# A Vision Transformer block on one core: attention in 32-row quadrants, a tile loop of six passes, layer norms from square sums, and the first gate ahead of the last Exp

## The chip, the core and the metric

The kernel runs on one core of one Trainium2 chip. The metric is the device time of one execution in microseconds (us), so lower is better. A core has five engines that each run their own program and meet at semaphores: PE (TensorE, matrix products and transposes), DVE (VectorE), ACT (ScalarE), POOL (GpSimd) and SP (SyncE, which here only issues transfers). PE's results land in PSUM, which has eight banks of 128 partitions by 512 floats; everything else stays in SBUF, 128 partitions wide.

## The reference

Inputs are 64 images of 3 x 64 x 64. Each gives 16 patches of 768 values, so there are 1024 tokens; D = 192, 12 heads of 16, a feed-forward width of 512.

```python
h = layernorm(patches @ W.T + b) * ln_w + ln_b                      # tokens
# attention
x = layernorm(h) * w + b
q, k, v = split(x @ Wqkv + bqkv);  q, k = elu(q) + 1, elu(k) + 1
params = silu(h @ Wb1) @ Wb2                                        # 5 per head
gate = sigmoid(tanh(sig(p0) * sig(p2) * cos(pi * (tanh(p1) - tanh(p3)))) * temp)
kv = cumsum(k outer v * (1 + gate));  z = cumsum(k)                 # over the 16 tokens of an image
out = layernorm(q . kv / q . z) per head                            # mn_w, mn_b
h = layernorm(h + out @ Wproj + bproj)
# feed-forward, weights rounded to -1, 0, 1 and activations to 8 bits
y = silu(gate) * up, with gate, up = quant(rmsnorm(h)) @ Q(w_in).T
h = layernorm(h + quant(rmsnorm(y)) @ Q(w_out).T)
```

## The kernel before

**Tiles and stages.** The 1024 tokens are 8 tiles of 128 tokens (tile = 8 images of 16 tokens). Every engine's program is written out by hand in the order in which it runs; a call such as `features(i - 2)` inside `for i in range(...)` means that in pass i the engine does that step for tile i - 2. There is no scheduler: an instruction that waits on a semaphore holds back everything behind it on its engine.

- **Front loop** (10 passes): PE turns the patches (`x_turn`, L976) and embeds them (`embed`, L1020, 12 matmuls in a pass), DVE and POOL do the token layer norm (`h_stats`, L623; `token_norm`, L618; POOL `token_rstd`, `h_rstd`, `token_affine`), PE turns the normed tile (`h_turn`) and makes q, k, v (`qkv`, L1044/L1045), ACT takes the Exp (`qkv_evac`, L353) and DVE the elu features (`features`, L632/L634). The weights of the feed-forward are scaled, rounded and clipped in between: absolute sums on DVE (`weight_sum`), a mean (`weight_mean`), rounding on ACT, clipping on DVE in two steps (`ternary_a`, `ternary_b`). `fold_mn` (DVE, pass 4) prepares the projection; its product with `mnb_mat` (PE, L1108/L1109) stands in pass 5 behind `qkv(3)`.
- **Transition**: the gates of tiles 0 to 3 and 4 to 7 (`gate_hidden`, L1056; `gate_tables`, a Silu on ACT, L371; `gate_products`, L1063; `gate_params`; `gate_sin`; `gate_end`; DVE `gate_a`, `gate_b`, `gate_c`), and the turning of the rounded weights (`turn_win`, `turn_wout`). All Exp stand ahead of the first Silu, so ACT loads its tables twice in the whole program.
- **Tile loop** (19 passes, DEPTH = 11): in pass i tile i starts and tile i - 11 ends. Attention of a tile: q and k are turned on PE (`turn_q`, `turn_k`, three 128 x 128 each), q is copied by ACT into a block layout (`q_evac`, 4 copies), k by DVE; `scores` are three matmuls of 128 x 512 (L1167), one for four heads, masked by DVE (`mask_scores`, L752, 128 x 512 each) to the causal blocks of the 16-token images; `attend` (L1186, 12 products, one for each head; the trace shows 24 records) gives the outputs with heads on partitions, `o_evac` and `turn_o` bring tokens back to partitions. Then the head norm (`o_square`, `head_var`, POOL `head_rstd`, `head_norm`), `turn_an`, `an_evac` (L437), `project` (L1219/L1220), and the residual (`attn_add`) with a layer norm by BATCH_NORM_STATS and _AGGREGATE. The feed-forward: `quant_in`, `turn_xq`, `xq_evac`, `ffn_gate` (L1240/L1241), `ffn_up`, `swish` (ACT, L458), `swiglu` (DVE, L860), `mid_square` (ACT, L462), `gain_mid` (POOL, L278), `max_mid`, three small scale steps, `quant_mid` (ACT, L468), `turn_z`, `z_evac`, `ffn_out`, `last_add`, a layer norm again (`last_norm`, L893), and the output transfer on SP's queue.

PSUM banks are reused by hand: in the loop banks 0 and 1 hold scores, 4 and 5 turned tiles, 2 and 3 gate and up, 6 attention and projection, 7 turned outputs.

## Time and profile before

| | |
|---|---|
| median of 2 runs | 166.28 us (165.64 to 166.93) |
| the profiled execution's own time | 161.22 us |
| its span in the trace | 158.8 us |
| PE busy | 132.3 us, 83% of the span, 782 instructions |
| DVE busy | 120.1 us, 76%, 392 instructions |
| ACT busy | 85.1 us, 54%, 179 instructions |
| POOL busy | 83.1 us, 52%, 116 instructions |

The span runs from the first to the last event of the profiled execution; 2.4 us of its own time lie around it. That execution is 5.1 us (3%) shorter than the median of the two runs, so sums of durations are made against 161.22 and carried to the median as a ratio. Busy shares are means over stages with different limits. The stages lie, by the start of PE's attention on a tile and by what the lines do, at about 0 to 62.7 us (front), 62.7 to 80.2 (transition), 80.2 to 126.5 (loop with attention) and 126.5 to 156.7 (drain: the feed-forward of the last four tiles).

### The profile page before, as it was taken

To read this page: it belongs to the slowest core of one execution; us is meant where nothing else is said; L and a number is where in the kernel's file an instruction comes from. 1 tells how busy PE (TensorE), PEld (TensorE's weight loads), DVE (VectorE), ACT (ScalarE), POOL (GpSimd) and SP (SyncE) were. 2 spreads that over 40 slices of the span, in tenths; PEclk is the share of its full clock that TensorE was granted. 3 is DMA by queue.
4 is the path that set the end of the run, shared out by engine and by line. 5 is a ranking of instruction groups with operands and counts; after the bars stand their busy time and mean duration, and the time that the engine had idled before them with its cause. 6 is when DMAs were issued, how large, how long until landed. Compare 5 with 4: busy or idle time off the path is not lost.

```text
span 158.8 us, 2697 instructions
## 1 busy us (share of the span) xinstructions
PE 132.3 (83%) x782; PEld 83.8 (53%) x782; DVE 120.1 (76%) x392; ACT 85.1 (54%) x179; POOL 83.1 (52%) x116
## 2 busy tenths in 40 slices
PE   0497999889999979898997999999999986866260
PEld 0356367778888844555554555445555543433140
DVE  2126379877987788983774798987999979898962
ACT  3115201756226352288717567487788678589720
POOL 7300018757777646990005246265754967576631
PEclk9999999999999999999999999999999999999955
DMA  4999428600000000000000000000000000000021
GB/s 107 226 321 319 155 59 274 157 0 0 0 2 4 0 0 0 0 2 0 0 4 0 2 0 4 0 0 0 4 0 2 4 2 0 0 27 25 25 74 50
DMA packets 6111, 7.34 MB, mean 46 GB/s; under 512 B 1745, under 2 KB 4593, under 8 KB 6098
## 3 DMA queue, kind: packets, MB, share of 16 engines
q1 hardware_dynamic: 5778, 6.69, 13.3%
q0 software_dynamic: 96, 0.20, 0.9%
q10 hardware_dynamic: 224, 0.30, 0.8%
q8 instruction: 6, 0.10, 0.2%
q14 instruction: 7, 0.06, 0.1%
HBM read 6.39 MB, written 0.79 MB: 45 GB/s over the span
## 4 chain that ended last, share of the span: by engine, by line
PE 39%; DVE 33%; issue 8%; ACT 7%; DMA 6%; POOL 3%; SPq 1%; POOLq 0%; DVEq 0%; ACTq 0%
PE ps L1167 12%; DMA x_in<-in_x_dram 6%; PE ps L1186 3%; PE ps L1220 3%; POOL st L241 2%; DVE qk L634 2%; ACT xT L414 2%; PE ps L976 2%; PE ps L1219 2%; DVE wabs L643 2%; DVE e_qk L632 2%; PE ps L1199 2%; DVE st L612 2%; DVE y L893 2%; PE ps L1129 1%
## 5 line engine op out<-in xcount | busy, mean ns | idle before, releaser
L265 POOL TENSOR_TENSOR RO<-VO,neg_half 128x12 f32<-128x12 f32 x8 | 18.4, 2298 | 24.9 <-DVE VO L807 24.9
L1167 PE MATMUL ps<-xT,x_in 128*128 128x512 f32 x48 | 25.0, 612 | 1.9 <-ACT xT L414 1.9
L332 ACT COPY xT<-ps 128x512 f32<-128x512 f32 x9 | 9.2, 1097 | 18.8 <-PE ps L976 18.8
L752 DVE TENSOR_TENSOR xT<-ps,mask 128x512 f32<-128x512 f32 x24 | 16.5, 686 | 3.5 <-PE ps L1167 3.1
L1020 PE MATMUL ps<-tokwT,xT 128*128 128x192 f32 x96 | 17.1, 328 | 0.0
L414 ACT COPY xT<-ps 32x384 f32<-32x384 f32 x32 | 15.0, 469 | 3.6 <-PE ps L1129 2.8
L1020 PEld LDWEIGHTS ps<-tokwT,xT 128*128 128x128 f32 x96 | 15.4, 190 | 0.9 <-issue 0.9
L976 PE MATMUL ps<-ident,x_re 128*128 128x128 f32 x48 | 9.0, 349 | 7.2 <-DVE x_re L556 6.8
L241 POOL TENSOR_TENSOR st<-st,neg_half 128x1 f32<-128x1 f32 x8 | 4.3, 544 | 20.0 <-DVE st L614 20.0
L278 POOL TENSOR_TENSOR x_in<-x_in,gout_bc 128x512 f32<-128x512 f32 x8 | 10.2, 1271 | 7.9 <-ACT x_in L468 6.0
L353 ACT ACTIVATE e_qk<-ps,cst,h 128x384 f32<-128x384 f32 x8 | 5.4, 670 | 15.3 <-PE ps L1045 15.3
L1044 PE MATMUL ps<-wq_a,hT 128*128 128x384 f32 (+1 forms) x32 | 10.7, 414 | 1.2 <-DVE wq_b L604 1.2
L976 PEld LDWEIGHTS ps<-ident,x_re 128*128 128x128 f32 x48 | 7.4, 181 | 7.9 <-issue 6.3
L1045 PE MATMUL ps<-wq_b,hT 65*128 65x384 f32 (+1 forms) x32 | 10.4, 405 | 0.0
L1167 PEld LDWEIGHTS ps<-xT,x_in 128*128 128x128 f32 x48 | 7.4, 189 | 5.1 <-issue 5.0
L556 DVE COPY x_re<-x_in 128x1024 f32<-128x1024 f32 x6 | 4.1, 690 | 7.1 <-DMA x_in<-in_x_dram 7.1
L1272 PE MATMUL ps<-woutT,zqT 128*128 128x192 bf16 x32 | 4.6, 273 | 4.7 <-DVE z L876 3.9
L246 POOL TENSOR_TENSOR h<-st,half_pow 128x2 f32<-128x2 f32 x8 | 5.7, 711 | 5.2 <-DVE st L625 5.2
L252 POOL TENSOR_TENSOR y<-y,tlnw_bc 128x192 f32<-128x192 f32 x8 | 6.2, 779 | 4.0 <-DVE y L618 4.0
L1044 PEld LDWEIGHTS ps<-wq_a,hT 128*128 128x128 f32 x32 | 5.6, 189 | 4.3 <-issue 2.1
L458 ACT ACTIVATE x_in<-ps,st 128x512 f32<-128x512 f32 x8 | 5.5, 683 | 3.3 <-PE ps L1241 3.3
L618 DVE TENSOR_SCALAR y<-y,st 128x192 f32<-128x192 f32 x8 | 3.0, 380 | 5.3 <-POOL st L241 5.3
(201 smaller groups left out, 352.0 us busy)
## 6 DMA issues: line engine op xcount, KB each, us to landing
x_in<-in_x_dram SPq DMA_DIRECT2D x6, 512.0 KB, 6.3
win_s<-in_L_ffn_w_in_dram SPq DMA_DIRECT2D x1, 768.0 KB, 7.3
out_dram<-y SPq DMA_DIRECT2D x8, 96.0 KB, 1.6
tokw_a<-in_L_tok_W_dram SPq DMA_DIRECT2D x1, 384.0 KB, 6.4
wq_a<-in_L_attn_Wqkv_dram SPq DMA_DIRECT2D x1, 288.0 KB, 3.2
wout_a<-in_L_ffn_w_out_dram SPq DMA_DIRECT2D x1, 256.0 KB, 6.0
gout_bc<-in_L_ffn_g_out_dram SPq DMA_DIRECT2D x1, 256.0 KB, 4.7
tokw_b<-in_L_tok_W_dram ACTq DMA_DIRECT2D x1, 192.0 KB, 3.4
```

Of the source, the lines that this page charges most:

```text
L241: g.tensor_tensor(c(t, R1), c(t, VE1), neg_half[:, 0:1], ALU.pow).then_inc(s["r1"], 1)
L252: link(g.tensor_tensor(y[:, t, :], y[:, t, :], tlnw_bc[:], ALU.mult))
L265: g.tensor_tensor(RO[:, t % 2, :], VO[:, t % 2, :], neg_half[:], ALU.pow).then_inc(s["ro"], 1)
L278: g.tensor_tensor(yg[:, t % 2, :], yf[:, t % 2, :], gout_bc[:], ALU.mult).then_inc(s["yg_done"], 1)
L332: a.copy(xT[:, g, k, :].rearrange("p (n w) -> p w n", w=GRID), ps[:, k % 2, :].rearrange("p (w n) -> p w n", w=GRID)).then_inc(s["xt_act"], 1)
L414: a.copy(qB[r, t % 2, :].rearrange("p (c j n) -> p c j n", c=HC, j=4)[:, :, j, :], ps[r, 4, 0:HC * P].rearrange("p (c n) -> p c n", c=HC)) ...
L752: v.tensor_tensor(pT[:, t % 2, cc * 4 * P:(cc + 1) * 4 * P].rearrange("p (j n) -> p j n", j=4), ps[:, (0, 1, 0)[cc], :].rearrange("p (j n) ...
L976: ins = m.transpose(ps[:, k % 2, wp * P:(wp + 1) * P], v[:, (2 * wp + k % 2) * P:(2 * wp + k % 2 + 1) * P], ident[:])
L1020: ins = m.matmul(ps[:, 2 + t % 2, 0:D], xT[:, g, k, o:o + P], tokwT[:, k, :], start=(k == 0), stop=(k == KC - 1))
L1044: m.matmul(o, hT[:, 0, tk], wq_a[:, cols], start=True, stop=False)
L1045: m.matmul(o, hT[0:DR + 1, 1, tk], wq_b[:, cols], start=False, stop=True).then_inc(done, 1)
L1167: m.matmul(ps[:, bank, :], kT[:, t % 2, cc * P:(cc + 1) * P], qB[:, t % 2, cc * 4 * P:(cc + 1) * 4 * P], start=True, stop=True).then_inc(s ...
```

## The change

- **Attention in quadrants.** An image's 16 tokens lie inside one group of 32 partitions, so a 128-token tile is four groups of 32 that never mix. `features` now writes q and k into rows of 48 per head (the padding is zero), and a new DVE step, `turn_qk`, turns 32 x 32 blocks inside SBUF: `qT` (block-diagonal for a pair of heads) and `kT`. `scores` become 24 matmuls of 32 rows by 64 columns into one bank, one `mask_scores` of 128 x 384 remains of three, and `attend` becomes 48 matmuls of 32 rows by 17 columns which leave the outputs with tokens on partitions. `turn_q`, `turn_k`, `q_evac`, `k_evac`, `o_evac` and `turn_o` go.
- **Layer norms.** Of the attention's norm the mean is taken out beforehand: `fold_mn` centres the projection's columns, a new `residual_row` centres its bias, and `attn_add` subtracts the residual's own mean. ACT sums the squares (`attn_square`), DVE needs one small step (`attn_var`); `attn_norm` goes, since `last_add` works on the unscaled `y`. Of the last norm PE gives the mean by a 193rd column of the out-projection (`wcol`), ACT the square sum (`last_square`).
- **Weights.** Absolute sums and the cast of the rounded weights move to ACT (`weight_abs`, `cast_weight`); DVE clips in one step. PE's product with `mnb_mat` moves from pass 5 behind `qkv` to pass 4 ahead of it.
- **Gates.** Silu is taken as Tanh on ACT and a product on DVE (`gate_silu`). The first gate's hidden layer, Tanh, parameters and Sin stand ahead of the last tile's Exp.
- **Loops.** The front's q, k, v, features and turns lie one, two and three passes behind where they were (11 passes). The tile loop is six passes deep and each engine has a new order in it.

```diff
-    DEPTH = 11
+    LAST = 6
+            def turn_qk(t):
+                dve.wait_ge(s["qk_done"], t + 1)
+                v.transpose(qT[:, t, :].rearrange("p (b w) -> p b w", b=NB), q)
+                v.transpose(kT[:, t, :].rearrange("p (b j w) -> p b j w", b=NB, j=2), k).then_inc(s["qk_turned"], 1)
+            def scores(t):
+                pe.wait_ge(s["qk_turned"], t + 1)
+                if t >= 1:
+                    pe.wait_ge(s["p_done"], t)
+                for b in range(NB):
+                    for j in range(P // HP):
+                        r = slice(HP * j, HP * (j + 1))
+                        ins = m.matmul(ps[r, 0, b * 2 * HP:(b + 1) * 2 * HP], kT[r, t, b * HP:(b + 1) * HP],
+                                       qT[r, t, b * 2 * HP:(b + 1) * 2 * HP], start=True, stop=True)
+                ins.then_inc(s["s_mm"], 1)
+            def attend(t):
+                pe.wait_ge(s["p_done"], t + 1)
+                for hd in range(H):
+                    for j in range(P // HP):
+                        r = slice(HP * j, HP * (j + 1))
+                        ins = m.matmul(ps[r, (1, 7)[t % 2], hd * HE:(hd + 1) * HE], pT[r, t % 2, hd * HP:(hd + 1) * HP],
+                                       vaug[r, t, hd * HP:hd * HP + DH + 1], start=True, stop=True)
+                ins.then_inc(s["pv_mm"], 1)
             def gate_hidden(g):
+                pe.wait_ge(s["hT_ev"], TPH * (g + 1))
                 if g == 0:
-                    pe.wait_ge(s["wsc"], 1)
+                    pe.wait_ge(s["wsc"], 2)
+            def weight_abs(i):
+                    a.activation(q, w, ACT.Abs,
+                                 accum_out=wabs[0:n, 2 * i + k:2 * i + k + 1]).then_inc(s["abs_in"], 1)
             def gate_tables(g):
-                a.activation(siluT[:, g, :], ps[:, g, :], ACT.Silu).then_inc(s["silu"], 1)
+                a.activation(siluT[:, g, :], ps[:, 3 * g, :], ACT.Tanh, scale=0.5).then_inc(s["th"], 1)
+            def gate_silu(g):
+                v.scalar_tensor_tensor(out=siluT[:, g, :], in0=siluT[:, g, :], scalar=1.0, in1=ps[:, 3 * g, :],
+                                       op0=ALU.add, op1=ALU.mult).then_inc(s["silu"], 1)
+            def attn_square(t):
+                a.activation(junk3, y[:, t, :], ACT.Square, scale=D ** -0.5, accum_out=c(t, SS3)).then_inc(s["ss3"], 1)
+            def last_square(t):
+                a.activation(junk6, z2[:, t % 2, :], ACT.Square, bias=c(t, NM6),
+                             accum_out=c(t, SS6)).then_inc(s["ss6"], 1)
```

Three places of the order, before and after. First PE in a steady pass of the tile loop, from one tile's feed-forward to the next attention. Before, where `xT` is the block layout of q or the masked scores, `oT` the outputs with heads on partitions and `an` the normed outputs:

```order
L1186 MATMUL ps<-xT,vaug 32x128 x12
L1167 MATMUL ps<-xT,x_in 128x512
L1230 MATMUL ps<-ident,xr 128x128
L1231 MATMUL ps<-ident,xr 128x128
L1167 MATMUL ps<-xT,x_in 128x512
L1210 MATMUL ps<-ident,an 128x128
L1211 MATMUL ps<-ident,an 128x128
L1199 MATMUL ps<-ident,oT 128x128 x3
L1167 MATMUL ps<-xT,x_in 128x512
L1129 MATMUL ps<-ident,qk 128x128 x3
L1219 MATMUL ps<-wps_a,anT 128x192
L1220 MATMUL ps<-wps_b,anT 128x192
```

After (`L1090` the scores, `L1109` the attention, `L1156` and `L1167` gate and up):

```order
L1167 MATMUL ps<-winT_a,xqT 128x512
L1168 MATMUL ps<-winT_b,xqT 128x512
L1179 MATMUL ps<-ident,x_in 128x128 x4
L1090 MATMUL ps<-qT,kT 32x64 x24
L1122 MATMUL ps<-ident,an 128x128
L1123 MATMUL ps<-ident,an 128x128
L1192 MATMUL ps<-woutT,zqT 128x193 x4
L1137 MATMUL ps<-wps_a,anT 128x192
L1138 MATMUL ps<-wps_b,anT 128x192
L1146 MATMUL ps<-ident,xr 128x128
L1147 MATMUL ps<-ident,xr 128x128
L1109 MATMUL ps<-vaug,pT 32x17 x48
```

The nine turns of q, k and o are gone, `project` now stands between the turn of `an` and the attention of the next tile, and the attention is the last thing ahead of the next `ffn_gate` (L1156).

Second, PE in the front around pass 4. Before, `fold_mn`'s product (L1108) comes behind the q, k, v of the same pass:

```order
L1030 MATMUL ps<-ident,h 128x128
L1031 MATMUL ps<-ident,h 65x128
L1020 MATMUL ps<-tokwT,xT 128x192 x6
L1044 MATMUL ps<-wq_a,hT 128x384
L1045 MATMUL ps<-wq_b,hT 128x384
L1044 MATMUL ps<-wq_a,hT 128x192
L1045 MATMUL ps<-wq_b,hT 128x192
L1108 MATMUL ps<-wp_a,mnb_mat 128x192
L1109 MATMUL ps<-wp_b,mnb_mat 128x192
```

After, it and the sum over `wabs` stand ahead of q, k, v and of the next embedding (L1008):

```order
L1018 MATMUL ps<-ident,h 128x128
L1019 MATMUL ps<-ident,h 65x128
L1209 MATMUL ps<-wp_a,mnb_mat 128x192
L1210 MATMUL ps<-wp_b,mnb_mat 128x192
L1214 MATMUL ps<-wabs,ones_mat 128x1
L1032 MATMUL ps<-wq_a,hT 128x384
L1033 MATMUL ps<-wq_b,hT 128x384
L1032 MATMUL ps<-wq_a,hT 128x192
L1033 MATMUL ps<-wq_b,hT 128x192
L1008 MATMUL ps<-tokwT,xT 128x192 x6
```

Third, ACT around the last Exp, from the rounding of the out-projection on. Before, with L353 the Exp and L371 the Silu:

```order
L353 ACTIVATE e_qk<-ps,cst,h 128x384
L356 ACTIVATE vaug<-ps,h 128x12x16
L371 ACT_TABLE_LOAD
L371 ACTIVATE siluT<-ps 128x512
L414 COPY xT<-ps 32x3x128 x4
L377 ACTIVATE gt<-ps 128x48 x4
L371 ACTIVATE siluT<-ps 128x512
L397 ACTIVATE gt<-gt 128x48
```

After, with L391 the Sin, L348 the Exp, L381 and L387 the Tanh of the gates, and L395 the gate's last Tanh:

```order
L364 ACTIVATE wout_a<-wout_a,cst,wsc 128x512
L364 ACTIVATE wout_b<-wout_b,cst,wsc 64x512
L391 ACT_TABLE_LOAD
L391 ACTIVATE gt<-gt 128x48
L348 ACT_TABLE_LOAD
L348 ACTIVATE e_qk<-ps,cst,h 128x384
L351 ACTIVATE vaug<-ps,h 128x12x16
L381 ACTIVATE siluT<-ps 128x512
L395 ACTIVATE gt<-gt 128x48
L396 ACTIVATE gt<-gt,temp_bc 128x48
```

Behind these the second gate's Sin and Tanh load a table each, and the first `swish` one more: six loads in the program where there were two.

## Rows read from the trace of the kernel before

**Rows 1.** Busy time by stretch: loop, then drain; from:to, length, PE, PEld, DVE, ACT, POOL, PEclk, DMA, GB/s.
```profile
80.20:126.50 46.30, 44.97 (x333) 24.67 (x336) 38.73 (x129) 30.86 (x75) 24.52 (x18) 1.00 0.01 2
126.50:156.70 30.20, 18.71 (x123) 10.66 (x123) 25.82 (x115) 20.20 (x42) 18.24 (x23) 0.90 0.07 23
```
**Rows 2.** Chain that ended last: start us, us, engine, output, line; attention starts, last norm.
```profile
80.22 0.79 PE ps L1186 x24
...
91.72 0.86 PE ps L1186 x24
...
112.75 0.79 PE ps L1186 x24
...
126.48 0.84 PE ps L1186 x24
...
156.28 0.38 DVE y L893
```
**Rows 3.** Timeline of PE, a loop pass: start us, us, engine line operation, count.
```profile
117.25 0.49 PE L1219 MATMUL ps<-wps_a,anT 128*128 128x192 f32 x2
...
118.19 0.39 PE L1240 MATMUL ps<-winT_a,xqT 128*128 128x512 bf16 x1
118.51 0.39 PE L1241 MATMUL ps<-winT_b,xqT 64*128 64x512 bf16 x1
...
119.47 0.86 PE L1186 MATMUL ps<-xT,vaug 128*32 128x128 f32 x24
```
**Rows 4.** Timeline of ACT in the same pass.
```profile
119.43 0.69 ACT L458 ACTIVATE x_in<-ps,st 128x512 f32<-128x512 f32 x1
...
122.72 0.37 ACT L437 COPY anT<-ps 128x256 f32<-128x256 f32 x1
123.05 0.33 ACT L423 ACTIVATE sq<-ps 128x192 f32<-128x192 f32 x1
...
123.43 0.63 ACT L462 ACTIVATE x_in<-x_in 128x512 f32<-128x512 f32 x1
```
**Rows 5.** Timeline of DVE, then of POOL, in a front pass.
```profile
47.09 0.34 DVE L623 BATCH_NORM_STATS2 st<-h 128x6 f32<-128x192 f32 x1
...
49.87 0.35 DVE L632 TENSOR_SCALAR e_qk<-e_qk 128x384 f32<-128x384 f32 x1
50.26 0.62 DVE L634 SCALAR_TENSOR_TENSOR qk<-ps,h,e_qk 128x384 f32<-128x384 f32 x1
...
50.75 0.59 POOL L253 TENSOR_TENSOR h<-y,tlnb_bc 128x192 f32<-128x192 f32 x1
```
**Rows 6.** Timeline of PE in the front, then a gate's products.
```profile
49.15 2.12 PE L1020 MATMUL ps<-tokwT,xT 128*128 128x192 f32 x12
51.10 0.81 PE L1044 MATMUL ps<-wq_a,hT 128*128 128x384 f32 x2
...
53.05 0.28 PE L1115 MATMUL ps<-wabs,ones_mat 128*128 128x1 f32 x2
...
71.98 1.00 PE L1063 MATMUL ps<-wb_s,siluT 128*128 128x60 f32 x8
```
**Rows 7.** Timeline of ACT around its second table load.
```profile
69.46 0.42 ACT L356 ACTIVATE vaug<-ps,h 128x192 f32<-128x192 f32 x1
69.90 1.28 ACT L371 ACT_TABLE_LOAD   x1
71.19 0.60 ACT L371 ACTIVATE siluT<-ps 128x512 f32<-128x512 f32 x1
```
**Rows 8.** Timeline of ACT in the drain: last tile's swish and second quantization.
```profile
144.36 0.67 ACT L458 ACTIVATE x_in<-ps,st 128x512 f32<-128x512 f32 x1
...
150.46 0.80 ACT L468 ACTIVATE x_in<-x_in,cst,st 128x512 f32<-128x512 f32 x1
```
**Rows 9.** Groups of instructions by line: line engine op xcount | busy us, mean ns | idle.
```profile
L278 POOL TENSOR_TENSOR x_in<-x_in,gout_bc 128x512 f32<-128x512 f32 x8 | 10.2, 1271 | 7.9 <-ACT x_in L468 6.0 <-DVE x_in L860 2.0
L860 DVE SCALAR_TENSOR_TENSOR x_in<-ps,st,x_in 128x512 f32<-128x512 f32 x8 | 5.9, 742 | 0.0
```

## What is predicted, and from which rows

> **What bounds the kernel now.** I read the busy time by stretch first, then the chain that ended last, then timelines of one pass. With attention running, PE is busy 44.97 of 46.30 us, DVE 38.73 in 129 instructions and ACT 30.86 [rows 1]: PE sets the pace. The chain gives the pace: attention starts on tile 0 at 80.22, tile 2 at 91.72, tile 5 at 112.75 and tile 7 at 126.48 [rows 2], so 13.73/2 = 6.87 us for a tile in the steady part. Behind tile 7 comes a drain of 30.2 us in which no engine is full (DVE 25.82, PE 18.71), and the last norm ends at 156.28 + 0.38 = 156.66 [rows 1, 2]. The output transfer takes the span to 158.8. The granted clock is 1.00 in the loop and 0.90 in the drain [rows 1]; I leave it as it is, as no step of the sum turns on it. So the end is: start of tile 7's attention, plus a drain. I work out both for the changed order. The sum is made on the profiled execution (161.22 us, span 158.8); the median, 166.28, is 1.031 of it, and I carry the result over by that ratio.
>
> **The front, +2.3 us (0 to 3).** A DVE pass runs from the statistics of h at 47.09 to the start of the features at 49.87, 2.78 us; the features end at 50.26 + 0.62 = 50.88. POOL ends the tile at 50.75 + 0.59 = 51.34, so a pass cannot be under 4.3 us [rows 5]. Moving features a pass back therefore gains at most about 1 us in passes 2 and 3, in each of which one features call is missing. The sums of weights leave DVE: priced by the 0.39 us from start to start of 384 columns [rows 5], 1536 columns are about 1.6 us, but they stood in pass 3 and 5, where the loss below takes their room. That loss: in pass 4 PE now waits for `fold_mn`, which DVE does behind the whole norm of the pass. After it PE has two products of 192 columns and a sum (0.95 and 0.3 by columns), q, k, v (51.10 to 53.05, 1.95) and the next embedding (49.15 to 51.10, 1.95 to 2.1) [rows 6], 5.3 us in all, before DVE gets its next tile. DVE meanwhile has about 3.2 us (rest of `fold_mn` 1.6, features 1.0, statistics 0.66), so it waits 2 us. Passes 5 to 7 each get a `turn_qk`, which no row shows: 384 and 192 columns, from 0.2 (if it is as cheap as issue) to 1.0 (twice the 0.35 of 384 columns and half of it again); I take 0.65, nearest to the 0.35 row. With the five small steps of `residual_row` at 0.30 each less what PE's embedding covers, the last tile's statistics come 2.3 us later than before.
>
> **The transition, +5.5 us at tile 2's attention (0 to +8).** Two orders matter. PE: the first gate now waits for the second weight mean (pass 7), and then stand `gate_hidden(0)` about 2 (2048 column steps against the 2304 of q, k, v), q, k, v of tiles 5, 6 and 7 at 1.95 each, products 1.0 for 8 weight loads [rows 6], `gate_hidden(1)` 2 and scores 1.0. That ends at about 77.3, and ACT behind it: Sin load 1.28, Exp load 1.28, one Exp. A load takes 1.28 us and the next instruction starts at 71.19, 0.01 after it; the instruction ahead ended at 69.88, 0.02 before it [rows 7]. So four more loads are 5.1 us of ACT, of which I put two on the path (Exp for tile 7, Sin for gate 1) and two behind PE's weight turns. Tile 0's attention comes at 81.3 instead of 80.22. Tile 1's then needs the second gate's parameters, a `gate_a` and `o_square(0)` on ACT behind the Sin: 87.6. Ahead of tile 2 stand the 28 turns of weights (at least 0.125 each by the products' rate, 3.5 in all) and their two copies, 0.8 to 1.0 each, with an_evac and project behind these: 97.2 against 91.72. Tile 3 follows at 102.3 and tile 4 at 108.7.
>
> The Trainium skill, ScalarE: Activation LUTs, What ACT_TABLE_LOAD costs, gives about 1283 ns for the load and 1380 ns of drain around it, 2.66 us for a switch. The load agrees with the row here; the drain doesn't, as the gaps of 0.02 and 0.01 show [rows 7]. By the page the four loads would be 10.6 us and not 5.1, and the start would slip by a further 2 to 3.
>
> **The loop, 6.8 us a tile (6.0 to 9.0), as before.** PE loses per tile three scores of 512 columns and nine turns. It gets 24 score and 48 attention products, which no row shows in this form. Bounds for attention: in the trace an f32 product makes two records, so 96 of them. Weight loads of 128 columns come at one per 0.125 us (8 in 1.00) [rows 6], so 32 columns are 0.03; if the four quadrants of a head run at once, 24 groups of 0.03 and 0.2 of latency are 0.9 us; if all 96 follow one another, 2.7. What speaks for the lower end is the old attention: 24 records of 128 columns in 0.86 [rows 3], 0.036 each, where 128 columns alone take about 0.11 (192 take 1.95/12 = 0.163), so products for different column groups do overlap. They shared the rows, though, and these do not. I take 1.6 for attention and, by the same reasoning (48 records of 64 columns, 0.85 to 2.6), 1.0 for scores. PE then has 1.6 + 1.0, gate and up 2 x 0.71 (118.19 to 118.51 + 0.39) [rows 3], eight turns 1.0, project and out 0.65 each: 6.3 us. DVE has about 20 instructions a pass, at 38.73/129 = 0.30 [rows 1] 6.0. But neither sets the pace; a ring across ACT and PE does. In one pass ACT does swish 0.69, o_square 0.33 and a little, z_evac (0.60, and 0.25 of waiting for PE's turn of it), mid_square 0.63 + 0.1, an_evac 0.37 [rows 4]; PE goes on with project (117.25 to 118.19, 0.94 with its wait) [rows 3], turn_xq and a change of tile 0.35, attention 1.6, gate and first half of up 0.71, and only then may the next swish start. The sum is 0.69 + 0.38 + 0.25 + 0.60 + 0.72 + 0.37 + 0.1 + 0.94 + 0.35 + 1.6 + 0.71 + 0.1 = 6.81. So freeing PE gains nothing per tile: 6.87 becomes 6.8. Attention of tile 5 starts at 115.4 and of tile 7 at 129.0, 2.5 later than before.
>
> **The drain, -1 us.** Four swishes are left after tile 7's attention, as before. Now `quant_mid` of a tile stands ahead of the next tile's swish on ACT, so a pass is swish to quantization to swish: swish 0.67, swiglu 0.74, gain 1.27, max about 0.7 (like the swiglu), small scales 0.9: 4.3 us, plus quantization 0.80 [rows 8, 9], 5.1 to 5.7 a pass. Before, deeper staging let several tiles run at once, but its last tile took 150.46 - 144.36 = 6.1 us from swish to quantization [rows 8]; now 4.3. From tile 4's swish at 131.3 three passes (5.75, 5.7, 5.0) give 147.75, the last quantization is at 152.05, and the leg from there to the end is taken as before (156.66 - 150.46 = 6.2): 158.25. The square sums on ACT stand in place of two small statistics on DVE, so I cost the norms at nothing.
>
> **Sum.** 156.66 becomes 158.25, the span 160.4, the profiled execution 162.8, +1.0%. On the median: 168 us.
>
> **Rivals.**
>
> (B) *Faster, about 162.5 us.* Quadrants run fully at once: attention 0.9 in place of 1.6. The ring is then 6.1, close to DVE's 6.0. Four steady tiles and three attentions of the transition save 0.7 each, 4.9 us: span 155.5, 157.7 against 161.22, and on the median 162.5. For it: the 0.036 us a record of the old attention [rows 3]. Against: one row shows nothing of rows apart. It decides from about 1 us of attention. A cheaper transition (the two loads on the path hidden behind PE's q, k, v) would come to the same sign.
>
> (C1) *Slower, about 180 us.* Quadrants follow one another: attention 2.7 and scores 2.6. PE's pass is then 6.3 + 2.7 = 9.0 and PE the bound; over the transition and steady tiles that is 12 us. It decides from 0.25 us more per product group than taken. For it: the sums of a head all go into one bank. The Trainium skill, TensorEngine Tiling (Array Packing), Gotcha 1: PSUM Pressure, says that "Different row tiles cannot access same PSUM bank simultaneously"; by that rule this is the case that comes. No row of before shows two row tiles at once, and here each row tile writes its own partitions, so I give it less than the rows' own hint.
>
> (C2) *Slower, about 173 us.* The transition goes as the loads and waits add up: four loads all on the path and not two (2.6 more), and the weight turns and second gate one after the other (about 2.5 more). Then tile 2's attention comes near 102 and everything after it 5 later.
>
> **How the numbers follow.** Forecast 0.33, (B) 0.30, (C1) 0.13, (C2) 0.24. A difference under 2%, 3.3 us, is about what a measurement of this kernel cannot tell from none. The forecast, 168, is inside 2% (163 to 169.6); (B) is over 2% faster, (C1) and (C2) over 2% slower: faster 0.30, no difference 0.33, slower 0.37. The range leaves out (C1) and the far end of (B): 158.5 (attention 0.9 and the two loads hidden) to 177 (C2 with the far ends of the front).
>
> **What would show it.** In the profile of the changed kernel: DVE idle about 2 us in the front's pass 5, released by PE's embedding; six ACT_TABLE_LOAD of 1.28; attention of tile 2 near 97; attention (48 products) at 1.6 and scores at 1.0; 6.8 from one attention to the next, with swish waiting for PE and PE for an_evac; last swish near 148 and last norm near 158. Wrong would be an attention at 0.9 or 2.7, a pass in which DVE never waits (DVE is then the bound), or a front that is no later than before.

## The result, and the profile after

The changed kernel takes 192.49 us (median of 11 runs, 185.5 to 197.3) where the kernel before takes 166.25 (10 runs, 160.12 to 171.72). The forecast was 168 and the range ended at 177, so the change is slower than every case that was worked out, (C1)'s 180 among them, and not for (C1)'s reason. The runs of either kernel spread with the clock that TensorE was granted, whose mean was 0.742 in the changed kernel's run of 185.5 us and 0.681 in that of 197.3, 0.973 and 0.913 in runs of 160.06 and 166.14 us of the kernel before, so the ratio, 1.157 with an interval of 1.146 to 1.167, is that of the faster runs of each, and the profile that follows is of a run of 194.8 us at 0.685.

The page of the profile of the changed kernel, busy times and granted clock in 40 slices (a digit is tenths of full speed):

```profile
span 193.0 us, 4245 instructions
PE 153.0 (79%) x1622; PEld 97.2 (50%) x1622; DVE 106.4 (55%) x359; ACT 85.4 (44%) x184; POOL 72.8 (38%) x101
PEclk9999999996999655896555555555555555555555
```

DVE has 14 us less to do than before and POOL 10, as the change intends. PE has 21 more, and from the nineteenth slice (87 us) on the clock falls to half and stays there. The stretches of the transition, the loop (tile 2's attention to tile 7's) and the drain, with the columns of [rows 1]:

```profile
62.00:65.00 3.00, 0.58 (x4) 0.28 (x2) 2.28 (x9) 1.04 (x2) 2.35 (x5) 0.93 0.00 0
65.00:78.00 13.00, 12.86 (x28) 7.47 (x29) 6.62 (x18) 4.30 (x10) 5.16 (x9) 0.50 0.00 0
78.00:84.00 6.00, 5.79 (x65) 3.33 (x63) 2.74 (x8) 5.64 (x8) 0.00 (x0) 0.98 0.00 1
84.00:87.00 3.00, 0.00 (x0) 0.00 (x0) 1.82 (x5) 1.60 (x5) 0.00 (x0) 1.00 0.01 3
87.00:94.00 7.00, 5.30 (x228) 4.72 (x231) 3.94 (x14) 5.63 (x13) 1.44 (x1) 0.60 0.02 5
105.40:152.30 46.90, 43.61 (x804) 26.50 (x803) 25.79 (x92) 22.27 (x59) 22.37 (x19) 0.50 0.02 5
152.30:190.90 38.60, 26.32 (x171) 12.41 (x170) 22.61 (x81) 20.25 (x49) 15.57 (x20) 0.50 0.04 14
```

Twice PE stands still here, from 62.6 to 65.1 and from 84 to 87 (a third time in the front, told below), and the clock is at 0.50 (1.2 GHz of 2.4) shortly after each. After the first it is back at 78; after the second it does not come back in this run. The second still ends with the first gate: `attend(0)` waits for `gate_done`, which DVE's product of the values with the gate sets at 86.95. The profile names no releaser ("issue"); the timelines of DVE and PE:

```profile
85.99 0.96 DVE L725 TENSOR_TENSOR vaug<-vaug,gate 128x768 f32<-128x768 f32 x1
87.05 0.98 PE L1109 MATMUL ps<-vaug,pT 32*32 32x17 f32 x96 [3.25 <-issue]
```

In the kernel before, the loop's row reads 1.00 [rows 1]. The attentions on the chain show the pace; they answer to [rows 2]:

```profile
87.05 0.98 PE ps L1109 x68
...
105.45 1.41 PE ps L1109 x96
...
120.45 1.41 PE ps L1109 x96
131.09 1.41 PE ps L1109 x96
141.72 1.41 PE ps L1109 x96
152.35 1.41 PE ps L1109 x96
```

A tile takes 10.6 us instead of 6.87. Put beside the forecast, start of tile 0's attention, of tile 2's, of tile 7's, end of the last norm:

| | tile 0 | tile 2 | tile 7 | last norm |
|---|---|---|---|---|
| before | 80.22 | 91.72 | 126.48 | 156.66 |
| forecast | 81.3 | 97.2 | 129.0 | 158.25 |
| changed kernel | 87.05 | 105.45 | 152.35 | 190.91 |
| with idle products (e5) | 83.28 | 98.16 | 130.40 | 168.0 |

So of the 34.3 us that the last norm is later, 13.7 are there at tile 2, 12.1 more at tile 7 and 8.4 in the drain. The last line is an experiment told below: in it, at the full clock, the forecast's times up to tile 7 are met within 2 us.

### The profile page after: what moved, and what is told of

Read it like the earlier page. It is cut to its first block, busy times and chain, and to the rows that moved or that the text cites. A ratio compares the mean times of both kernels' runs of the same rounds, so it can differ in the third digit from the quotient of the medians.

```text
span 193.0 us, 4245 instructions
## 1 busy us (share of the span) xinstructions
PE 153.0 (79%) x1622; PEld 97.2 (50%) x1622; DVE 106.4 (55%) x359; ACT 85.4 (44%) x184; POOL 72.8 (38%) x101
## 4 chain that ended last, share of the span: by engine, by line
PE 58%; DVE 19%; issue 8%; ACT 7%; POOL 3%; DMA 2%; POOLq 0%; DVEq 0%; ACTq 0%
PE ps L1109 6%; PE ps L1090 4%; PE ps L1137 4%; PE ps L1138 4%; PE ps L1179 3%; PE ps L1032 3%; PE ps L1033 3%; DMA x_in<-in_x_dram 2%; PE ps L1156 2%; PE ps L1192 2%; PE ps L1167 2%; PE ps L1168 2%; PE ps L1157 2%; PE ps L964 2%; POOL st L238 2%
## 5 line engine op out<-in xcount | busy, mean ns | idle before, releaser
L1008 PE MATMUL ps<-tokwT,xT 128*128 128x192 f32 x96 | 17.1, 328 | 0.0
L1008 PEld LDWEIGHTS ps<-tokwT,xT 128*128 128x128 f32 x96 | 15.6, 190 | 0.9 <-issue 0.9
L1109 PE MATMUL ps<-vaug,pT 32*32 32x17 f32 x768 | 11.3, 207 | 4.7 <-issue 3.3
L1109 PEld LDWEIGHTS ps<-vaug,pT 32*32 32x32 f32 x768 | 10.5, 145 | 7.3 <-issue 5.6
L1137 PE MATMUL ps<-wps_a,anT 128*128 128x192 f32 x16 | 7.9, 598 | 5.3 <-DVE st L888 3.9
L868 DVE SCALAR_TENSOR_TENSOR x_in<-ps,st,x_in 128x512 f32<-128x512 f32 x8 | 6.0, 751 | 11.0 <-PE ps L1168 9.2
L1090 PE MATMUL ps<-qT,kT 32*32 32x64 f32 x384 | 11.8, 297 | 0.2 <-issue 0.2
L348 ACT ACTIVATE e_qk<-ps,cst,h 128x384 f32<-128x384 f32 x8 | 5.4, 670 | 13.7 <-PE ps L1033 13.7
L1179 PE MATMUL ps<-ident,x_in 128*128 128x128 f32 x32 | 8.9, 434 | 3.0 <-ACT x_in L479 3.0
L1090 PEld LDWEIGHTS ps<-qT,kT 32*32 32x32 f32 x384 | 9.8, 158 | 2.8 <-issue 2.6
L267 POOL TENSOR_TENSOR st<-st,half_pow 128x2 f32<-128x2 f32 x8 | 5.6, 701 | 13.1 <-DVE st L800 13.1
L463 ACT ACTIVATE xqT<-ps,cst 128x256 bf16<-128x256 f32 x8 | 3.8, 473 | 14.8 <-PE ps L1147 14.8
L793 DVE SCALAR_TENSOR_TENSOR y<-y,st,ps 128x192 f32<-128x192 f32 x8 | 3.3, 415 | 11.8 <-PE ps L1138 11.8
L486 ACT ACTIVATE zqT<-ps,cst 128x512 bf16<-128x512 f32 x8 | 5.5, 688 | 9.7 <-PE ps L1179 9.7
```

The source lines that it names most:

```text
L1008: ins = m.matmul(ps[:, 2 + t % 2, 0:D], xT[:, g, k, o:o + P], tokwT[:, k, :], start=(k == 0), stop=(k == KC - 1))
L1090: ins = m.matmul(ps[r, 0, b * 2 * HP:(b + 1) * 2 * HP], kT[r, t, b * HP:(b + 1) * HP], qT[r, t, b * 2 * HP:(b + 1) * 2 * HP], start=True, ...
L1109: ins = m.matmul(ps[r, (1, 7)[t % 2], hd * HE:(hd + 1) * HE], pT[r, t % 2, hd * HP:(hd + 1) * HP], vaug[r, t, hd * HP:hd * HP + DH + 1], s ...
L1137: m.matmul(o, anT[:, t % 2, 0:P], wps_a[:], start=True, stop=False)
L1179: ins = m.transpose(ps[:, 5, k * P:(k + 1) * P], yr[:, t % 2, k * P:(k + 1) * P], ident[:])
```

## The experiments

Two theories were put against each other. **G**: the half clock follows stretches in which PE stands still, and is what costs. **Q**: products on a 32 x 32 part of the array leave it so idle that the clock cannot hold while they run.

### e1 to e4: filling the gaps, filling the loop, taking the small products away

An idle product in the experiments reads a constant and writes a bank that is free until the real product overwrites it:

```diff
+            def warm(n, bank):
+                for _ in range(n):
+                    m.matmul(ps[:, bank, :], ident[:], wq_a[:, 0:512], start=True, stop=True)
```

e1 puts them into the waits ahead of the loop: `warm(3, 1)` ahead of `gate_hidden(0)` and of `attend(0)`, `warm(1, 7)` ahead of `attend(1)`, `warm(1, 0)` ahead of `turn_wout`.

> Eight idle full-array products (128x512 f32, 0.87 us each at the full clock) fill PE's three waits before the loop: 3 ahead of gate_hidden(0), 3 ahead of attend(0), 1 ahead of attend(1), 1 ahead of turn_wout. Theory G (gaps): the half clock follows the stretches of about 3 us in which PE stands still, and the loop holds the full clock once it enters with it: granted clock 1.00 from 65 us on, a tile every 6 to 7 us, about 160 us. Theory Q (quadrants): the loop cannot hold it, since its products use one sixteenth of the array each: clock 0.50 again within the first passes, a tile every 10.6 us, about 185 us (only the 6 us lost at 65 to 78 come back).

e2 adds `warm(1, 0)` behind `attend(i + 1)` in every pass from the second on, and nothing ahead of the loop.

> One idle full-array product (128x512 f32) behind each attention of the loop, nothing ahead of it. Theory G: the loop is entered at half clock and has few still stretches, so the added work can only lengthen a pass by its 1.7 us until the clock comes back, which it does within some passes; 180 to 190 us. Theory Q: the added product is what the array lacks: the clock rises in the first passes of the loop and a tile then takes 6.5 to 7.5 us, about 165 to 170 us. If neither, 12.3 us a tile at 0.50 and about 203 us.

e3 shortens the loops that issue the products of a tile:

```diff
-                for b in range(NB):
+                for b in range(1):
...
-                for hd in range(H):
+                for hd in range(1):
```

> Leaves out work: of the scores' 24 products and the attention's 48 only the first 4 of each are done, so the attention is not computed. Theory Q: without the quadrant products the rest of PE's work is dense, the clock rises in the loop, a tile takes about 6 us, about 160 us. Theory G: the clock stays where the transition leaves it, 0.50, and a tile takes 10.6 - 2.7 = 7.9 us, about 170 us.

e4 is e1 and e2 together.

> The fillings of e1 and of e2 together. Theory G: as e1 with up to 0.87 us more a tile, 160 to 166 us, no better than e1. Theory Q: here alone the loop runs at the full clock: 7 us a tile, about 162 us, where e1 gives 185.

Measured, medians of two runs each: e1 181.87 us (178.92 and 184.82), e2 188.67 (187.31, 190.02), e3 183.91 (182.69, 185.14), e4 184.38 (179.61, 189.16); the kernel before beside them 159.66 to 167.56. Stretches of e1, its three parts at full, half and full clock:

```profile
64.00:88.00 24.00, 22.16 (x262) 12.62 (x260) 16.27 (x46) 16.23 (x35) 7.52 (x13) 1.00 0.01 2
90.00:123.00 33.00, 31.62 (x543) 18.65 (x543) 14.28 (x47) 12.98 (x32) 12.46 (x10) 0.50 0.01 2
125.00:147.00 22.00, 17.34 (x448) 10.83 (x448) 18.81 (x70) 16.13 (x44) 16.69 (x15) 1.00 0.04 12
```

Stretches of e3, its loop and its drain:

```profile
94.00:140.00 46.00, 37.92 (x191) 17.52 (x190) 26.30 (x91) 23.34 (x62) 23.16 (x19) 0.50 0.00 1
140.00:176.00 36.00, 25.94 (x83) 11.41 (x81) 23.59 (x83) 20.16 (x50) 17.59 (x20) 0.50 0.04 14
```

Filling the wait ahead of `gate_hidden(0)` keeps the clock at 1.00 through the transition, so that fall was the still stretch's. The second fall came all the same, at 90, behind two shorter stills (0.75 and 1.63 us) that the idle products did not cover. So e1 missed theory G's 160 us. Theory Q falls with e1 and e3 together: in e1 the loop runs at 1.00 from 125 to 147 with all the small products, and in e3, with 64 of the 72 of each tile gone, the clock stays at 0.50 to the end. (e3 alone would not do, as PE also has less to do in it, 37.92 of 46.00 us; its 183.91 us missed both theories' times.) At the full clock e1's swishes start 6.54, 7.05 and 6.90 us apart (127.46, 134.00, 141.05, 147.95), at half clock 8.6 and more. e2 came within theory G's 180 to 190 us, e4 missed both theories' numbers. Their clock rose inside the loop, near 117 and 127, but so did e1's near 124 without any filling there. Why the loop, once at half clock, stays there so long was open after these four.

### e5, e6 and e8: filling everything

> More idle full-array products: 3 ahead of gate_hidden(0), 4 ahead of attend(0), 3 ahead of attend(1), 2 ahead of turn_wout, one of 256 columns ahead of each project of the loop, and in the drain four of 384 columns a pass. Theory G (the half clock comes from stretches in which PE stands still and goes when they are filled, whatever fills them): granted clock 1.00 from 48 us to the end, a tile every 6.5 to 7.1 us (the two spacings at the full clock in e1), swish to swish 5 to 6 us in the drain, last norm near 158, 160 to 165 us. Theory Q (quadrant products leave PE idle in the eyes of the clock): the clock falls at the first attentions again, near 88 to 90, and the time is about 180 us as in e1.

> As e5 without the product ahead of project, so that the loop has only the change's own work, quadrant products among it, with both ends filled. Theory G: no difference from e5 or up to 2 us less, 158 to 165 us. Theory Q: the clock falls inside the loop, a tile takes 8.6 to 10.6 us from there on, 175 to 185 us.

e5 and e6 lengthen e1's fillings (4 ahead of `attend(0)`, 3 ahead of `attend(1)`, 2 ahead of `turn_wout`) and fill the drain from pass 8 on. Only e5 has, in the loop:

```diff
+                if 1 <= i and i + 1 < TILES:
+                    warm(1, (1, 7)[(i + 1) % 2], 256)
                 if 0 <= i - 1 < TILES:
                     project(i - 1)
```

> As e5, with the drain's idle products begun one pass earlier (pass 7), where e5's clock fell at 131 us. The prediction's sum, which had no clock in it, gave the attention of tile 7 at 129.0, the last swish at 147.75 and the last norm at 158.25. If that sum was right in everything but the clock: granted clock 1.00 from 48 us on, tile 7 at 130 to 131 as in e5, last swish 148 to 150, last norm 158 to 161, 1.00 to 1.03 of the kernel before. If the order of the drain costs more than summed: clock 1.00 but last norm beyond 163.

Measured: e5 172.80 us, 1.074 of the kernel before (1.070 to 1.079); e6 176.68 (173.60 and 179.76); e8 172.01, 1.069 (1.061 to 1.077). e5 and e6 missed theory G's times, and e8 took the second of its two branches (last norm beyond 163). Stretches of e5, its clock at 1.00, 0.50 and 1.00:

```profile
48.00:131.00 83.00, 77.61 (x1400) 50.61 (x1402) 56.05 (x187) 48.85 (x113) 38.96 (x44) 0.99 0.01 4
132.00:145.00 13.00, 11.29 (x28) 5.04 (x28) 8.91 (x29) 5.87 (x16) 7.42 (x8) 0.50 0.03 9
146.00:168.00 22.00, 19.22 (x80) 9.95 (x79) 12.25 (x45) 12.18 (x30) 7.66 (x11) 1.00 0.04 14
```

e5 is the changed kernel at the full clock up to tile 7: attentions at 83.28, 98.16 and 130.40, and 6.45 us a tile between tiles 2 and 7. It lost the clock again in pass 7, the one between the two fillings. e8 filled that pass too, and its drain ran at 1.00, but the swishes of the last tiles stood 7.53, 7.37 and 6.48 us apart. The idle products ahead of `turn_z` probably lie on the path there: with fewer of them, in e13 below, the same swishes stand 0.6 to 0.7 us closer. e6 has the loop unfilled: in its profiled run, of 179.76 us, the clock fell near 109, inside the loop, and was back only at 130. Theory Q had forecast that, but its reason was gone with e1 and e3, and e6's other run took 173.60 us at a mean clock of 0.940, that of e5's run of 172.72. So whether the loop needs its filling is not shown by e5 and e6.

### e7: a like still stretch in the kernel before

```diff
             gate_sin(0)
             gate_params(1)
+            for _ in range(8):
+                link(a.copy(sq[:, 1, 0:192], tokwT[:, 0, :]))
             gate_end(0)
```

> The kernel before with eight idle copies of 192 columns on ACT, one behind the other, ahead of gate_end(0): the attention of tile 0 comes some 3 us later and PE stands still for about that long near 77 to 82. Nothing is left out. Theory G: the granted clock falls to 0.50 behind the stretch, which it never does in the kernel before, and the time grows by clearly more than the 3 us: 172 to 185 us. If only the changed kernel's work lets the clock fall (theory Q), the clock stays at 1.00 and the time grows by at most 3 to 3.5 us, 169 us.

164.69 us, 1.024 of the kernel before (1.017 to 1.031). Stretches around it:

```profile
74.00:80.00 6.00, 4.75 (x27) 2.85 (x26) 3.02 (x7) 4.62 (x17) 0.00 (x0) 1.00 0.00 0
80.00:85.00 5.00, 4.06 (x30) 2.40 (x31) 2.41 (x8) 1.49 (x4) 0.00 (x0) 0.66 0.02 3
85.00:92.00 7.00, 5.88 (x47) 3.42 (x46) 4.60 (x10) 4.01 (x10) 2.29 (x1) 1.00 0.00 1
```

PE stands still for 2.19 us, from 78.75 to 80.94. The clock falls in the kernel before as well, to half for some 3.5 us, and comes back by itself; the end is 2.9 us later (span 161.7 against 158.8), the delay of the copies and no more. Theory G had the fall right and its price of 172 to 185 us wrong. So a still stretch is enough to lose the clock in either kernel, and what differs is the way back: some 3.5 us there, and in the unfilled loops here 21 (e6), 33 (e1) and up to 100 us.

### e11: one product ahead of project, nothing else

> The changed kernel with one idle product of 256 columns (0.43 us) ahead of each project of the loop, where PE waits for last_mean, and nothing else. Nothing is done ahead of the loop, so the clock falls near 64 and 88 as in the changed kernel. Theory G' (the loop doesn't get the clock back because PE stands still in every pass ahead of project): the clock is back within some 10 us of the loop's start, as it was 4 to 8 us after each fall in the loops of e8 and e10, which have this product; tile spacing 6.5 to 7.5 us from about tile 3 on, then the drain falls to half clock; about 175 us. If the place of the product does not matter, it is as e2, which had twice the columns behind the attention: 0.50 until about 117 us, 188 us.

178.20 us. Its stretches ahead of the loop and in it:

```profile
88.00:106.00 18.00, 14.76 (x314) 10.77 (x306) 6.42 (x18) 8.21 (x18) 4.10 (x2) 0.50 0.01 3
107.00:143.00 36.00, 31.26 (x906) 20.05 (x893) 29.71 (x108) 26.52 (x71) 24.93 (x22) 1.00 0.02 6
144.00:172.00 28.00, 19.43 (x59) 8.64 (x58) 15.59 (x57) 14.59 (x34) 11.69 (x14) 0.50 0.05 15
```

The clock was lost as in the changed kernel, entered the loop at half, and was back at 107, in the first filled pass; attentions then stand 6.2, 6.55, 6.55 and 7.04 us apart (111.57, 117.75, 124.30, 130.85, 137.89). In e2, with twice as many columns behind the attention, the clock was back only near 117. The place where this product stands is the wait that the changed kernel has in its passes and the kernel before has not; PE's waits of the changed kernel's loop from 105 to 152 us (engine, line, waited for: us, times, longest):

```profile
PE ps L1137 <- DVE st L888: 2.4, 3, 0.8
PE ps L1137 <- ACT anT L444: 0.9, 2, 0.5
```

`project` (L1137) waits for `last_mean` (L888) because the out-projection and `project` share bank 6. In the kernel before the same view, from 92 to 126 us, lists no wait of PE at all. That the loop comes back late because of this stand-still (theory G') agrees with e11 and with a return inside e8's loop (0.50 only from 114 to 117). Two runs speak against it. In e1 from 101 to 123 us PE waits 0.9 us in all, never for `last_mean`, and the clock stays at 0.50; from 125 to 147 it waits 3.6 us for `last_mean`, up to 1.5 at a time, and the clock stays at 1.00. And e13, below, has e11's product from 88 us on and came back only at 109 (with two further stills, near 96 and 101). So the stand-still as the cause of the late return is not shown, and e11 may have worked as added full-size work as well as by filling a wait.

### e9 and e12: ordering the stills away

e9 changes the order and adds nothing: `gate_hidden(0)` into bank 1, so that it waits for `attnb` and not for the second weight mean; the rounding of the out-projection, `gate_end(0)` and `gate_tables(1)` ahead of the last Exp; `scores(1)` and `mask_scores(1)` earlier; the second gate's Sin and `turn_wout` in passes 1 and 2.

> The changed kernel with nothing idle added, but PE's waits ahead of the loop shortened by order: the first gate's hidden layer goes to a bank that is free earlier and no longer waits for the weight mean; the rounding of the out-projection, the first gate's end and the second gate's Tanh stand ahead of the last Exp; mask and scores of tile 1 come earlier; the second gate's Sin and the out-projection's turns move into passes 1 and 2. The attentions of tiles 0 to 2 come some 4 us earlier than in e1 at the same clock (79, 83, 94). Theory G: with the stretches short, the clock holds up to the loop at least, and the time is under e1's 181.9; 160 to 178 us, by where the clock falls. If only filled waits hold the clock, it falls near 85 and the time is above 180.

e12 mends a wait in e9 and moves `project`:

```diff
-                if 0 <= i - 4 < TILES:
-                    ffn_out(i - 4)
                 if 0 <= i - 1 < TILES:
                     project(i - 1)
...
+                if 0 <= i - 4 < TILES:
+                    ffn_out(i - 4)
                 if 0 <= i - 2 < TILES:
                     ffn_gate(i - 2)
```

> e9 with its own fault mended (winT_b's copy and the second gate's DVE steps later, the first gate's Silu product earlier) and with project ahead of ffn_out in PE's order, last_add and last_mean behind attn_add in DVE's, so that project no longer waits for last_mean. Nothing idle is added. Theory G': with that wait out of every pass the loop gets the clock back by itself; 160 to 172 us. If it doesn't, half clock from about 85 us on as in e9, and 175 to 186 us.

e9 took 186.59 us, e12 194.10. e9's attention of tile 0 comes at 78.0, 9 us earlier than in the changed kernel, and the clock still falls at about 82. Neither was free of stills ahead of the loop: in both, PE stops inside the 48 records of `scores(1)`, for 1.49 us in e9 and 1.62 in e12, of which more below. So they don't test what the orders alone would give. e12 is a miss: it takes away the wait for `last_mean`, but DVE now stands at `last_add` until PE has done `ffn_out` behind the attention, and the next pass's steps stand behind that. A tile takes 12.15 us at half clock, and PE's waits with their releasers in it are now others:

```profile
126.54 0.61 PE L1159 MATMUL ps<-winT_a,xqT 128*128 128x512 bf16 x1 [1.64 <-ACT xqT L458]
132.32 1.01 PE L1140 MATMUL ps<-wps_a,anT 128*128 128x192 f32 x2 [0.46 <-ACT anT L439]
```

A wait moved is not a wait removed, and e12 does not tell whether a loop without any would come back.

### e10, e13 and e14: the orders with idle products

> The orders of e9 with the idle products of e8 in the loop (one of 256 columns a tile) and in the drain, none ahead of the loop. Theory G: clock 1.00 throughout, tile 2's attention near 94 in place of 98.2, last norm near 155, 0.97 to 1.00 of the kernel before. If the clock is lost ahead of the loop, 165 to 180 us.

> e10's transition with the same fault mended, project where the change has it, an idle product of 256 columns ahead of project, and in passes 7 to 12 one or two of them in the drain (e8 and e10 had four of 384, two of them on the way to turn_z). If those lengthened the drain's passes (7.4 us from swish to swish in e8), they are now 5.5 to 6 at the full clock, and the whole is 158 to 163 us; if the drain's own chain is 7 us long, 166 us or more.

> e12 and the idle products of e13. Theory G': clock 1.00 from about 90 us on, 6.0 to 6.5 us a tile since project waits for less, last norm near 152, 155 to 160 us: the first of these kernels at or under the kernel before. If the reordering brings a longer ring, 165 us or more.

e10 170.98 us, 1.056 (1.044 to 1.069); e13 167.52; e14 185.00. e10 and e14 missed theory G's times. e14 has e12's fault. e13 shows the drain of the changed kernel at the full clock with little added: swishes at 132.44, 139.34, 146.01 and 151.78, so 6.9, 6.7 and 5.8 us apart. In e10 the clock fell at 84, behind a still that no order explains, inside the 48 records of `scores(1)`, which wait for nothing after their first:

```profile
81.14 0.75 PE L1094 MATMUL ps<-qT,kT 32*32 32x64 f32 x37
83.76 0.43 PE L1094 MATMUL ps<-qT,kT 32*32 32x64 f32 x11 [1.87 <-issue]
```

All five kernels with `scores(1)` straight behind `attend(0)` stop at the same record, behind the 37th: 1.49 us in e9, 1.87 in e10, 1.62 in e12, 1.84 in e13 and 1.56 in e14, and in each the clock is at 0.50 at the latest 2.5 us after the products go on.

### e15 and e16: mended once more

e15 moves ACT's copies of the turned weights behind `o_square(1)` and puts `warm(2, 0)` between `attend(0)` and `scores(1)`; e16 adds `warm(2, 0)` on both sides of `turn_wout`.

> e13 with ACT's two copies of the turned weights moved behind o_square(1) and into pass 2 (in e13 they held back tile 1's squares, and PE stood still 4 us near 97 and 101), the second gate's DVE steps at the end of passes 1 and 2, and two idle products between attend(0) and scores(1), where e10 and e13 stood still for 1.8 us in the middle of 48 products that wait for nothing. Theory G': tile 3's attention near 97 to 99 in place of 103, everything after it 4 to 6 us earlier, span 159 to 161, within 2% of the kernel before. If the still in the products is one that comes wherever so many small products follow one another, it is there again, behind the idle ones.

> e15 with two idle products of 512 columns on each side of the out-projection's turns in pass 1. If the clock falls near 82 in e15 for want of dense work, it comes back sooner here, and the time is that of e15 or up to 3 us less; if the 3.5 us of idle products stand in the way of scores(2), it is up to 3 us more.

e15 took 160.74 us in its best run and 168.32 in the median of 4, e16 160.79 and 165.35; the kernel before, beside them, 160.06 at best and 161.35 in the median of 7. The profiled run of e15 (160.74 us), where from 50 us on the clock held but for some 4 us near 100 and the last 16:

```profile
48.00:96.00 48.00, 43.68 (x648) 30.86 (x646) 32.88 (x103) 26.82 (x57) 19.49 (x27) 0.97 0.01 2
97.00:102.00 5.00, 5.00 (x148) 3.15 (x136) 4.36 (x16) 4.20 (x11) 2.13 (x3) 0.66 0.01 3
103.00:142.00 39.00, 32.95 (x659) 19.84 (x658) 33.08 (x120) 29.04 (x77) 27.16 (x26) 1.00 0.03 11
143.00:157.00 14.00, 9.45 (x29) 4.67 (x27) 5.54 (x23) 5.93 (x13) 4.01 (x6) 0.50 0.05 16
```

Its span is 159.0 us, that of the kernel before 158.8: with the transition reordered and the clock nearly kept, no gain of the change is left to see. What it would be worth at the full clock throughout and without idle products no run shows. Neither version beats the kernel before, and both still lose the clock in some runs: e15's mean is 0.916 in its run of 160.74 us and 0.795 in that of 173.67. The still inside `scores(1)` is gone in e15 and e16, where 1.98 us of idle products stand ahead of it; why they take it away was not tested.

## Why the prediction was wrong

**The step that failed** is the sentence on the clock: "The granted clock is 1.00 in the loop and 0.90 in the drain; I leave it as it is, as no step of the sum turns on it." Every price of a PE step was taken from rows at the full clock. The prediction itself named two new waits of PE, for `fold_mn` in the front and for the second weight mean ahead of the first gate, without giving either a length (they came to 3.07 and 2.56 us); its sum has PE done at 77.3 and the first attention at 81.3 (PE stood still for 3.25 us there); and it has a loop in which PE is no longer the bound. It did not ask what the clock does then. The runs showed: 0.50 instead of 1.00 in loop and drain, and a tile in 10.6 us instead of 6.8, where e5 at the full clock takes 6.45. The rows that could have warned were there: in the drain of the kernel before, where PE is busy for 18.71 of 30.20 us, the mean is already 0.90, and its loop had PE at 44.97 of 46.30 us at 1.00 [rows 1]. A rival "the clock falls in the transition and PE's loop doubles" would have been worth 4 us a tile.

The Trainium skill, TensorE: Matmul & The Clock Gate, Part 1, says of the gate that "the default state is throttled, and activity releases the throttle". The falls agree: 0.50 after 2.56 and 3 us of standing still in the changed kernel, 0.66 on the mean of the 5 us behind the copies of e7. The changed kernel's loop does not: PE's records cover 43.61 of 46.90 us, and the clock stays at 0.50.

**The front** went as said, up to the clock. PE waits for `mnb_mat`; timeline of PE in the changed kernel:

```profile
42.77 0.59 PE L1209 MATMUL ps<-wp_a,mnb_mat 128*128 128x192 f32 x2 [3.07 <-DVE mnb_mat L675]
```

DVE then waits for the embedding; timeline of DVE:

```profile
49.92 0.36 DVE L621 TENSOR_TENSOR y<-ps,tokb_bc 128x192 f32<-128x192 f32 x1 [3.95 <-PE ps L1008]
```

PE's wait had no price in the forecast and took 3.07 us. Of DVE 2 were forecast and 3.95 came; the clock had fallen behind PE's wait (0.50 from 45 to 47 us), so the products that DVE waits for ran at half speed for a part. The last tile's statistics start at 65.80 against 62.66 before, 3.1 later where 2.3 was forecast.

**The transition** was forecast at +5.5 and cost 13.7. At the full clock it cost 6.4 to 8.2, idle products among it: tile 2 starts at 98.16, 98.90 and 99.90 in e5, e6 and e8, which are the same up to there. So the sum was right within 1 to 3 us, and the rest is the clock. PE is busy 12.86 of 13.00 us between 65 and 78, at half speed. The table loads are as priced, 1.28 us and nothing around them; ACT of the changed kernel:

```profile
80.82 1.28 ACT L391 ACT_TABLE_LOAD   x1
82.11 0.24 ACT L391 ACTIVATE gt<-gt 128x48 f32<-128x48 f32 x1
82.37 1.28 ACT L348 ACT_TABLE_LOAD   x1
83.67 0.67 ACT L348 ACTIVATE e_qk<-ps,cst,h 128x384 f32<-128x384 f32 x1
```

Four instructions, gaps of 0.01 and 0.02. The drain that the Trainium skill, ScalarE: Activation LUTs, What ACT_TABLE_LOAD costs, adds to a load did not come. Rival (C2), with all four loads on the path, came near in size for tile 2 (102 against 105.45), but e5's 98.16 with the same loads shows that they are not what made it late by so much.

**The loop** was forecast at 6.8 us and is 6.2 to 7.05 at the full clock (e1, e5, e11; one pass of e5 took 7.60), 10.6 at half. The size was right by luck, as two errors cancel. Two prices were too high: the attention is 0.98 and the scores 0.87, where 1.6 and 1.0 were taken. The scores of tile 0, still at the full clock:

```profile
80.78 0.87 PE L1090 MATMUL ps<-qT,kT 32*32 32x64 f32 x48
```

So (B)'s price was the true one, and its conclusion was not: of the 0.62 us that the attention is cheaper, the spacing in e11 shows 0.26 (6.55 for 6.81). The rest went mainly into one leg of the ring. From the start of `an_evac` to that of `project` 0.47 was summed, and e11 has 1.06, since `project` also waits for `last_mean`; timelines of ACT and PE in e11:

```profile
121.86 0.36 ACT L444 COPY anT<-ps 128x256 f32<-128x256 f32 x1
122.92 0.56 PE L1137 MATMUL ps<-wps_a,anT 128*128 128x192 f32 x2 [0.33 <-DVE st L888]
```

(C1) is out: 96 records in 0.98 us are 10 ns each, a third of the 28 that one after the other would need, though all go into one bank. The scores show it best: 48 records of 64 columns, all into bank 0, take 0.87 us, where one after the other they would need 2.6 at the 0.163 us that 192 columns take (12 in 1.95) [rows 6]. The rule of the Trainium skill, TensorEngine Tiling (Array Packing), Gotcha 1: PSUM Pressure, that row tiles cannot share a bank at one time, is not borne out by this measurement: each row tile here writes its own partitions, and products ran side by side. The block turns on DVE, in the groups by line cost 0.57 and 0.33, 0.90 for both where 0.65 was taken:

```profile
L657 DVE STREAM_TRANSPOSE qT<-qk 128x384 f32<-128x384 f32 x8 | 4.6, 572 | 0.1
L658 DVE STREAM_TRANSPOSE kT<-qk 128x192 f32<-128x192 f32 x8 | 2.7, 335 | 0.0
```

**The drain** was forecast at one us less than before. In the changed kernel its swishes stand 8.76 us apart at half clock (163.64 to 172.40), and at the full clock with little added 6.9, 6.7 and 5.8 (e13) where 5.75, 5.7 and 5.0 were summed: each 0.8 to 1.2 us longer. From a swish to its own quantization e13 takes 6.19, 5.96, 5.05 and, for the last tile, 4.43 us, where 4.3 was summed. The sum had nothing for other tiles' steps on DVE: in e13 `last_add` of one tile stands ahead of the maximum of another (L877), and `attn_add` (L793), which waits for `project`, ahead of its small scales (L826):

```profile
142.35 0.42 DVE L884 SCALAR_TENSOR_TENSOR z<-ps,st,y 128x192 f32<-128x192 f32 x1
...
142.87 0.67 DVE L877 TENSOR_REDUCE st<-x_in 128x1 f32<-128x512 f32 x1
144.22 0.41 DVE L793 SCALAR_TENSOR_TENSOR y<-y,st,ps 128x192 f32<-128x192 f32 x1 [0.68 <-PE ps L1142]
144.55 0.21 DVE L826 TENSOR_SCALAR st<-st 128x1 f32<-128x1 f32 x1
```

The last leg was right, 6.16 us from the last quantization to the end of the last norm (184.75 to 190.91) for 6.2.

**What stays open**: why the loop is at half clock for 21 us in one run and 100 in another. That the small products alone keep it there is excluded by e1 and e3; e11 points to the stand-still ahead of `project`, e1 and e13 speak against it, and no run shows a loop freed of it by order.

## What to carry to other kernels

Ask of every reordering what PE does while it waits: here the loop in which PE was the bound ran at 1.00, and a change that was to take some work off PE paid for it with every PE step at half speed. Make the sum twice, at both levels of the granted clock, and give "the clock falls here and does not return" a place among the rivals wherever the new order has a still stretch ahead of a loop. A few idle full-size products in a named wait are a cheap test of that, before anything is reordered.

## What the runs showed of the hardware that was not expected

- A still stretch of 2.19 us (e7) and of 3.25 (changed kernel) ahead of the loop cost the clock in both kernels, and so did one of 1.63 in e1; the return took some 3.5 us in the kernel before and never came in the profiled run of the changed one, in which PE's records cover 43.61 of 46.90 us of the loop.
- Products of 32 x 32, each with its own 32 rows and its own 32 output partitions and all into one PSUM bank, overlap: 48 records of 64 columns in 0.87 us at the full clock. 96 records of 17 columns take 0.98 us at the full clock and 1.48 at half (timelines of the changed kernel at 87.05 and 93.00), so half the clock makes them 1.5 and not 2 times longer.
- Long runs of small products can stop in the middle with nothing to wait for: 1.49 to 1.87 us at the same record in five kernels (e9, e10, e12, e13, e14), none in e15 with larger products ahead. The changed kernel has 1622 matmuls for 782, and its page shows 13 packets of instruction loading on one queue where the kernel before has 6; e15 has 13 too and no such stop. That the loading is the cause was not tested.
